# A step of slack, scores read in place, and every fourth weighting on another engine: the quantised heads of a six-layer kernel

## What was changed

Four edits, all in `quantised_layer`.

(a) The scores read `qk` in place. `qkb`, POOL's six copies and ACT's eighteen copies are gone, and so are the waits for them.

(b) One iteration more between steps: `remainder` runs at n = r + 2, `squares` and `exponential` at h + 3, `take_turned` at g + `LAG` + 2 and `weighted` at e + `LAG` + 3, so `turn` and `take_turned` of a head no longer stand in the same iteration. `xi` and `qi` have three buffers, `e2` four. `LAG` is 11 and `STEPS` 62, `TURN` 28. `HEADS + 2`, `+ 3`, `+ 4` and `+ 8`, at which the first layer-norm group stands, are left.

(c) `weigh` of a head with an odd number does only its first half on POOL. The second is an ACTIVATE on ACT (`Identity`, scale `fac`, bias `FLOOR`), between `above_clamp` and `shift`. A second semaphore `prob_act` counts these.

(d) DVE writes the constant `FLOOR` once (`memset` in a chain of small steps).

```diff
-        xi = ctx.sb("q_xi", [P, 2, QT, L], F16)
-        qi = ctx.sb("q_qi", [P, 2, QT * L], F16)
-        e2 = ctx.sb("q_e2", [P, 3, QT, L], I16)
+        xi = ctx.sb("q_xi", [P, 3, QT, L], F16)
+        qi = ctx.sb("q_qi", [P, 3, QT * L], F16)
+        e2 = ctx.sb("q_e2", [P, 4, QT, L], I16)
...
-        LAG = 10
-        STEPS = HEADS + LAG + 2
+        LAG = 11
+        STEPS = HEADS + LAG + 3
...
+        by_act = lambda heads: heads // 2
+        by_pool = lambda heads: heads * QT - heads // 2
...
 POOL
                 def weigh(p):
...
-                    for q in range(QT):
+                    for q in range(QT - p % 2):
...
 DVE
+                step(v.memset(k(K_FLOOR), FLOOR))
...
-                    j, part = divmod(n - 8, GROUP)
-                    fresh = n >= 8 and part == 0 and j < HEADS // GROUP
+                    j, part = divmod(n - 9, GROUP)
+                    fresh = n >= 9 and part == 0 and j < HEADS // GROUP
...
-                    if 0 <= n - LAG - 1 < HEADS:
-                        take_turned(n - LAG - 1)
+                    if 0 <= n - LAG - 2 < HEADS:
+                        take_turned(n - LAG - 2)
...
-                    if 0 <= n - 2 < HEADS:
-                        exponential(n - 2, 0)
+                    if 0 <= n - 3 < HEADS:
+                        exponential(n - 3, 0)
...
-                    if 7 <= n < 11:
-                        values(n - 7)
+                    if 8 <= n < 12:
+                        values(n - 8)
...
 ACT
-                    if h >= 2:
-                        act.wait_ge(rest, h - 1)
+                    if h >= 3:
+                        act.wait_ge(rest, h - 2)
...
+                def weigh(p):
+                    act.wait_ge(factor, p // GROUP + 1)
+                    if p >= 2:
+                        act.wait_ge(turned, p - 1)
+                    act.activation(pi[:, p % 2, 1, :], ex[:, p % NH, 1, :], ACT.Identity, scale=fac[:, p % NH, 1:2],
+                                   bias=kf[:, K_FLOOR:K_FLOOR + 1]).then_inc(prob_act, 1)
...
-                    if 0 <= n - 2 < HEADS:
-                        squares(n - 2)
+                    if 0 <= n - 3 < HEADS:
+                        squares(n - 3)
                     if n < HEADS:
                         above_clamp(n)
+                    if 0 <= n - LAG < HEADS and (n - LAG) % 2:
+                        weigh(n - LAG)
                     if n + 2 < HEADS:
                         shift(n + 2)
...
-                    if n % HG == HG - 1 and n < HEADS - NH:
-                        act.wait_ge(scores, n + 1)
-                        act.wait_ge(qk_ready, 6 if n < NH else 12)
-                        take(n // NH + 1, n % NH // HG)
...
 PE
-                    if h % HG == 0 and h < NH:
-                        pe.wait_ge(taken_first, 2 * group + 2)
-                    if h % HG == 0 and h >= NH:
-                        pe.wait_ge(taken, (h // NH - 1) * 6 + 2 * group + 2)
+                    if h % (2 * NH) == 0:
+                        pe.wait_ge(qk_ready, 6 * (h // (2 * NH) + 1))
...
-                                       qkb[at, group, q * P:(q + 1) * P], qkb[at, 3 + group, :], start=True, stop=True)
+                                       qk[at, group * T + b * L + q * P:group * T + b * L + (q + 1) * P],
+                                       qk[at, (3 + group) * T + b * L:(3 + group) * T + (b + 1) * L], start=True, stop=True)
...
-                    pe.wait_ge(prob, (g + 1) * QT)
+                    pe.wait_ge(prob, by_pool(g + 1))
+                    if g % 2:
+                        pe.wait_ge(prob_act, by_act(g + 1))
...
-                    if 0 <= n - 1 < HEADS:
-                        remainder(n - 1)
-                    if 0 <= n - LAG - 2 < HEADS:
-                        weighted(n - LAG - 2)
+                    if 0 <= n - 2 < HEADS:
+                        remainder(n - 2)
+                    if 0 <= n - LAG - 3 < HEADS:
+                        weighted(n - LAG - 3)
```

More of the change, by code:

```diff
@@ L1274, in quantised_layer @@
             S("proj"), S("evac"), S("qk_ready"), S("v_proj"), S("v_steps"), S("v_ready"))
-        taken_first, taken, minus, unit = S("taken_first"), S("taken"), S("minus"), S("unit")
+        minus, unit = S("minus"), S("unit")
+        prob_act = S("prob_act")
         ratio, prepared, in_stream, requanted = S("ratio"), S("prepared"), S("in_stream"), S("requanted")
@@ L1543, in factors @@
                     if j >= 2:
-                        v.wait_ge(prob, (j - 1) * GROUP * QT)
+                        v.wait_ge(prob, by_pool((j - 1) * GROUP))
+                        v.wait_ge(prob_act, by_act((j - 1) * GROUP))
                     v.tensor_tensor(group(fac, j), f1[:, :], over, ALU.subtract).then_inc(factor, 1)
@@ L1699, in above_clamp @@
                     act.wait_ge(offset, h + 1)
-                    if h >= 2:
-                        act.wait_ge(rest, h - 1)
+                    if h >= 3:
+                        act.wait_ge(rest, h - 2)
                     for q in range(QT):
-                        act.activation(xi[:, h % 2, q, :], lt[:, h % LT, q, :], ACT.Relu, bias=off[:, h % 4, q:q + 1]).then_inc(diff, 1)
+                        act.activation(xi[:, h % 3, q, :], lt[:, h % LT, q, :], ACT.Relu, bias=off[:, h % 4, q:q + 1]).then_inc(diff, 1)
+                def weigh(p):
[4 more added lines that the diff above has]
+                                   bias=kf[:, K_FLOOR:K_FLOOR + 1]).then_inc(prob_act, 1)
                 def squares(g):
@@ L1728, in restore @@
                     act.activation(batch(U, b), r8[:, b, :], ACT.Copy, scale=sc[:, S_R1:S_R1 + 1]).then_inc(requant, 1)
-                def take(b, group):
-                    for o in (group, 3 + group):
-                        act.activation(qkb[:, o, :], qk[:, b * L + o * T:b * L + o * T + L], ACT.Copy).then_inc(taken, 1)
                 def roots(g):
@@ L1871, in remainder @@
                         pe.wait_ge(expd, (r - 1) * QT)
-                    pe.matmul(ps[:, 5 + r % 2, :], K["identh"][:, :], xi[:, r % 2, :, :].rearrange("p q k -> p (q k)"), start=True, stop=False)
-                    pe.matmul(ps[:, 5 + r % 2, :], XI[:, :], qi[:, r % 2, :], start=False, stop=True).then_inc(rest, 1)
+                    pe.matmul(ps[:, 5 + r % 2, :], K["identh"][:, :], xi[:, r % 3, :, :].rearrange("p q k -> p (q k)"), start=True, stop=False)
+                    pe.matmul(ps[:, 5 + r % 2, :], XI[:, :], qi[:, r % 3, :], start=False, stop=True).then_inc(rest, 1)
                 def weighted(e):
```

41 lines of the change are left out of this document (18 added, 23 removed).

## The program it belongs to

```python
x_norm = fq(layernorm(x, g1, beta1), s_n1)
qkv = fq(einsum(x_norm, fq(w_qkv, s_wqkv)) + b_qkv, s_qkv)
attn = fq(einsum('bhnd,bhmd->bhnm', q, k) * ATTN_SCALE, s_attn)
# int_softmax(attn, s)
x_int = round(attn / s); x_int = x_int - max(x_int)
x0_int = floor(-0.6931 / s)
x_int = maximum(x_int, EXP_N * x0_int)
q = floor(x_int / x0_int); r = x_int - x0_int * q
exp_int = floor(((r + b_int)**2 + c_int) * exp2(EXP_N - q))
factor = floor(2**32 / sum(exp_int))
out = floor(exp_int * factor / 2**25) / 2**7
x_attn = fq(einsum(out, v) @ w_proj + b_proj, s_sv)
x = fq(x + x_attn, s_r1)          # then layernorm, MLP with gelu, both quantised
```

## The kernel as it stood

| | us |
|---|---|
| median of 3 runs | 1001.08 |
| lowest and highest | 995.55, 1005.19 |
| the profiled execution | 993.16 |
| its span, first to last instruction | 991.0 |
| PE busy | 856.0 (86%) |
| DVE busy | 730.0 (74%) |
| ACT busy | 570.0 (58%) |
| POOL busy | 528.4 (53%) |
| mean granted PE clock | 0.877 of full |

### Its profile

One profiled execution on the slowest core, in us unless ns is written; L12 is line 12 of the kernel. 1 busy time (PEld: TensorE's weight loads), 2 busy tenths in 40 slices (PEclk: granted clock), 3 DMA queues, 4 the chain that ended last, 5 costly groups with the idle time before them and its releaser, 6 DMA issues. The chain is left out here.

```text
span 991.0 us, 18113 instructions
## 1 busy us (share of the span) xinstructions
PE 856.0 (86%) x6186; PEld 587.9 (59%) x6186; DVE 730.0 (74%) x1562; ACT 570.0 (58%) x1005; POOL 528.4 (53%) x552
## 2 busy tenths in 40 slices
PE   8879999985989977878877689999999987767995
PEld 3334444443569932334353378888888846567995
DVE  6589999995576366977766776788888685583775
ACT  2755466421466638878835536777766165265662
POOL 0058999964036605898870024677777300034872
PEclk8889999997999985555659789999999989978997
DMA  5098999814000057000000663999993673203464
GB/s 146 25 239 222 220 250 231 213 36 96 1 2 2 1 170 121 1 2 1 1 1 1 157 168 98 284 268 266 257 266 117 178 219 107 64 28 107 166 236 153
DMA packets 80379, 126.89 MB, mean 128 GB/s; under 512 B 25536, under 2 KB 54992, under 8 KB 80288
## 3 DMA queue, kind: packets, MB, share of 16 engines
q1 hardware_dynamic: 75440, 115.53, 44.5%
q0 software_dynamic: 4848, 10.20, 3.0%
HBM read 97.13 MB, written 19.80 MB: 118 GB/s over the span
## 5 line engine op out<-in xcount | busy, mean ns | idle before, releaser
L512 POOL TENSOR_TENSOR hC<-hs,Cb 128x1024 f32<-128x1024 f32 x47 | 110.7, 2356 | 7.0 <-DVE hs L566 6.8
L566 DVE TENSOR_TENSOR_SCAN hs<-ps_l,dBu 128x1024 f32<-128x1024 f32 x48 | 109.5, 2281 | 0.2 <-POOL dBu L495 0.2
L749 PE MATMUL ps_l<-hC,selT 128*96 128x512 f32 x192 | 91.4, 601 | 1.0 <-POOL hC L512 1.0
L673 ACT ACTIVATE ps_l<-d_sp,Am 128x1020 f32<-128x1020 f32 x48 | 53.5, 1115 | 63.5 <-DVE hs L566 63.2
L734 PE MATMUL ps_l<-du,sel 96*128 96x512 f32 x192 | 74.0, 509 | 4.1 <-DVE dBu L554 4.1
L873 POOL TENSOR_TENSOR n_Pl<-n_PT,n_Ph 128x352 f16<-128x352 f32 x48 | 40.8, 853 | 64.9 <-ACT n_Ph L1001 47.4
L2278 POOL DMA_INDIRECT scratch_y<-m_o,m_xg x42 | 69.2, 1648 | 9.6 <-issue 9.6
L2917 POOL DMA_INDIRECT scratch_g<-g_U,g_slot x16 | 20.6, 1287 | 96.9 <-DVE g_who L3042 90.2
L2341 DVE TENSOR_TENSOR m_h_lo<-m_h,m_h_hi 128x512 f16<-128x512 f32 x62 | 42.8, 691 | 35.2 <-POOL m_h_hi L2255 32.3
L2255 POOL CAST m_h_hi<-m_h 128x512 f16<-128x512 f32 x50 | 40.5, 811 | 52.4 <-DVE m_h L2330 52.4
L734 PEld LDWEIGHTS ps_l<-du,sel 96*128 96x128 f32 x192 | 34.8, 196 | 56.6 <-DVE dBu L554 28.0
(11 more groups left out here) (576 smaller groups left out, 2948.3 us busy)
## 6 DMA issues: line engine op xcount, KB each, us to landing
d_sp<-scan_d SPq DMA_DIRECT2D x48, 512.0 KB, 5.2
m_sta<-in_m_ua SPq DMA_DIRECT2D x25, 512.0 KB, 4.4
m_stb<-in_m_ub SPq DMA_DIRECT2D x50, 256.0 KB, 5.5
m_std<-in_m_dn SPq DMA_DIRECT2D x25, 384.0 KB, 6.4
du_sp<-scan_du SPq DMA_DIRECT2D x48, 128.0 KB, 4.0
gw_dn_in<-gw_dn SPq DMA_DIRECT2D x10, 576.0 KB
scratch_x<-zero SPq DMA_DIRECT2D x1, 4416.0 KB, 16.0
m_xg<-scratch_x SPq DMA_DIRECT2D x21, 193.0 KB, 6.0
```

What stands on the lines that cost most here:

```text
L512: pool.tensor_tensor(hC[:, n % 3, :], hs[:, n % 2, :], Cb[:, which(n), :], ALU.mult).then_inc(weighted, 1)
L566: v.tensor_tensor_scan(hs[:, n % 2, ::step], dA(n)[:, ::step], dBu[:, n % 3, ::step], 0.0, ALU.mult, ALU.add).then_inc(scanned, 1)
L673: act.activation(dst[:, :, o:o + L - 1], d_sp[:, n % NSP, :].rearrange("p (b t) -> p b t", t=L)[:, :, o:o + L - 1], ACT.Exp, scale=Am[:, c ...
L749: mm = pe.matmul(ps[0:DI, 6 + half, :], selT[:, n % NG, :], hC[:, n % 3, half * BANK:(half + 1) * BANK], start=(n == STEPS), stop=(m == ST ...
```

## Expected

POOL was taken to pace the heads from n = 10 on; start -0.7, fill -2.2, steady part -8.3 and tail +1.6 sum to -9.6, from a median of 1001.08 to 991.5 us, range 984 to 1001.

## Measured

Change in run time: -1.3%.

The changed kernel takes 984.54 us (median of 4 runs, 982.85 to 987.27), the kernel before 999.82 (4 runs, 995.55 to 1005.19). The ratio is 0.9867, with a 95% interval of 0.9837 to 0.9897: 1.3% faster, beyond the 1% that a measurement of this kernel can tell. It was predicted at 991.5; the range of 984 to 1001 just holds it, by 0.5. The profiled execution takes 984.56, with a span of 982.5 and a mean granted clock of 0.876, against 993.16, 991.0 and 0.877.

The account below looks back on a forecast made before the run.

Parts of the forecast that it names:

- start: First score: without POOL's copies it starts 0.9 us earlier, less the added memset; -0.7, ends -0.9 and 0.
- fill: Quotient 0 to 11: one weighting fewer ahead of quotient 11, ACT's work decides; -2.2 us, ends 0 and -3.5.
- steady part: Quotient 11 to 47: 18 of 72 weightings leave POOL, 10.3 us, less 2.0 for gaps; net -8.3.
- tail: Last quotient to `statistics(1)`: `statistics(0)` now stands ahead of the last factors, delaying them; +1.6 us, ends 0 and +4.2.
- The bound and the pace: Heads from n = 10 on: POOL paces at 2.59 us without waiting, then 2.59 and 2.02 in turn.
- The allowance for gaps: Steady part: 2.0 us for gaps that open with POOL, PE and ACT level, between 0 and 7.
- ACT's price: Steady part: each of ACT's 18 added ACTIVATEs of 256 columns costs 0.40 us, bounds 0.40 and 0.48.
- The slack: Steady part: edit (b)'s extra iteration and third buffers let engines fill each other's gaps, else 2.59/2.02 meets ACT's 1.95/2.35.
- the forecast's own range: Whole kernel: POOL-paced with a gain of 6 to 13 us, 988 to 995; chance 0.50.
- clock rival: Heads and tail: denser work keeps PE's clock at the upper level; -13.0 us, 988.1; chance 0.12.
- The next engine: Steady part: half of POOL's 10.3 us returns as waits for `diff` or `turned`; about -4, 997; chance 0.30.
- The ring: Steady part: ACT's `weigh` and PE's `turn` wait on each other without slack; +13 us, 1014; chance 0.08.

Follow-up runs that it names:

- the three traces of each kernel: Changed kernel and kernel before, each run and profiled three times without further edits: medians 984.54, 984.26, 984.63 us against 999.82, 999.39, 998.48 us.

## Review

### Why the prediction was right, and where it was not

The terms, as means of the three traces of each kernel from the table (the first pair of traces alone in brackets):

| term | predicted | measured |
|---|---|---|
| start (cast to q0) | -0.7 | -0.8 (-0.8) |
| fill (q0 to q11) | -2.2 | -3.1 (-3.0) |
| steady part (q11 to q47) | -8.3 | -9.7 (-8.5) |
| tail (q47 to stats) | +1.6 | +1.3 (+2.3) |
| stats to experts | 0 | +0.1 (+0.8) |
| sum | -9.6 | -12.2 (-9.3) |

- **The bound and the pace** were right: POOL at 2.60 and 2.02 in turn, without brackets over most of the stretch, and 18 x 0.57 = 10.3 taken off. Taking back ACT's weighting gives the time back (98.42), which is the test of it. The signs on the other engines came too. In the kernel before DVE waited ahead of 22 of 37 `take_turned` between quotients 11 and 47, 19.9 us in all, and ACT ahead of 22 `squares`, 14.5 in all, for instance

```profile
438.95 0.42 DVE L1506 TENSOR_SCALAR q_PT<-ps_l 128x512 bf16<-128x512 f16 x1 [0.46 <-PE ps_l L1864]
448.14 0.66 ACT L1707 ACTIVATE ps_l<-ps_l,q_kf 128x512 f32<-128x512 f32 x1 [0.53 <-PE ps_l L1873]
```

  In the changed kernel's first trace DVE has no such wait, and ACT has nine with 4.1 us. Without a low projection quotient 11 to 47 is 88.24; 18 x 4.62 = 83.2 and eight `U` instructions make up all but about 1 us of it.
- **The allowance for gaps**, 2.0, was right in size (90.32 against the 90 to 91 expected), and is nearly all one event: PE's clock at an image's end. It is there in two traces of three.
- **The start** was right. DVE's memset has its place in the chain, and the score follows the cast. **The fill** was mis-sized: -3.1 where I took off 0.4 of the 2.6 that the rows gave, for DVE's work on the values, and no trace shows that it held anything. Quotient 11 comes after 25.2 us, and the rows gave 25.6.
- **The tail** was right in its first step. The last factors come 1.76 later behind the last quotient (4.98 to 6.74 from start to start; the prediction's 4.2 counts from the quotient's end); 1.6 was predicted. Moving the statistics behind them takes 1.25 of that back. But not all behind them comes later by as much: between traces with L1916 at 1.92 the third image's projection (L1902) starts 9.86 behind the last quotient and not 7.8, yet `statistics(1)` only 18.50 and not 17.5, 1.0 later. The mean of +1.3 contains the quick first trace.
- **ACT's price** was too low: 0.49 from start to start, not 0.40, just above my upper end of 0.48. I took half of `above_clamp` because the shape is the same; but that one reads int8, without a scale per partition, and this one reads f32 with one. The copies, in the same rows 3, could have warned: with neither scale nor bias per partition a piece of 256 columns takes 0.32 from start to start. The Trainium skill (VectorE: DVE Perf Modes, section on the TRN2 errata) gave an estimated 0.40 as well; the rows here decide against it. It changed little, as ACT stayed under the pace, but it is why ACT bounds the kernel at once when every head's half goes there.
- **The slack** failed as an explanation. I wrote that it lets ACT, PE and POOL fill up each other's gaps; the kernel without it is as fast in that part (88.78 against 88.24). In the changed kernel it moves 1.8 us from the fill into the tail. Only with the `U` instructions out of the way does it gain something, and how much stays open (2 to 6 us).
- **The median** was 7 us too high, and the forecast's own range, 988 to 995 for a gain of 6 to 13, does not hold 984.54; the wider range does, whose lower end came from the clock rival and from scatter. That the number lies inside is luck in good part. 1.3 of the 7 is the base, 999.82 by four runs where the prediction had 1001.08 by three. The sum was made against the first profiled execution, which is 3.5 us quicker inside this layer than the other two of the same kernel, with PE's clock higher at one projection and in the tail. Over all three of each kernel the traces give -12.2. The medians give -15.3 and -15.8. The other 3 us I can't place: the code ahead of the layer takes 372.8 to 375.6 us in the six traces, the code behind it 437.0 to 440.3 and once 447.5, so that three traces of each are too few. The chances put no measurable difference first (0.55) and over 1% faster second (0.36), and the second came: a sum of -9.6 stood just inside the bound of 10, and the quick base (2.3 below the mean of three in this layer) would have been enough to tip it.
- **The rivals.** PE's clock did not stay at the upper level, but it is there more often: over quotient 11 to 47 the granted clock is 0.56, 0.60 and 0.54 in the three traces, and before 0.55, 0.50 and 0.50. That is worth little by itself: with all weightings on POOL it was 0.57, and the stretch took 98.42, against 99.38 and 99.66 at 0.50. The next engine was reached for moments: by the prediction's own sign, waits of `quotient` on `xi` in the steady part, it came with each low projection (1.88 of the 2.08 us that POOL waits in the first trace), and otherwise it stands 0.23 us per pair behind. The ring did not close: `q_pi` on ACT has no brackets in the steady part of any of the three traces.

### What to carry to other kernels

When one engine sets the pace without waiting, count its instructions in the stretch that it paces, and move each one either to another engine or to a stretch where this engine waits: eight small instructions moved in time gave about as much per microsecond (3.95 for 4.2) as eighteen moved to another engine (10.2 for 10.3, from 98.42 to 88.24). Moving work to the next engine pays until that one's loop is as long, so work out both loops from start to start, with the price of the very operand types. And take the base of a sum from more than one execution: here the base was quicker than two others of the same kernel by a third of the predicted gain.

### What was not expected of the hardware

- PE's granted clock at one and the same place of one kernel was 0.50 in one execution and 1.00 in another (L1902 at 450.9: 2.91 and 1.55 us), after a window with PE busy 3.00 of 3.00 us in both.
- POOL's `quotient` takes 0.76 in the steady part and 1.05 or 1.06 at 386.5 to 394.4 in the fill, where DVE's cast of `qk` (at 386.53, for one, 0.42 us) runs beside it. And `weigh`, at 1.05 for a pair, takes 1.23 at 458.19 beside DVE's L1462, which reads two operands. That they lie beside each other is what the rows show; it wasn't tested alone.
- An ACTIVATE of 128x256 took 0.32 from start to start with neither scale nor bias per partition (bf16 to bf16, the copies), 0.40 with a bias per partition (int8 to f16, `above_clamp`) and 0.49 with both (f32 to f16, `weigh`). The price rises with each operand per partition; the input type changes with it in these rows, so the two weren't told apart.
